# A decoder layer on eight cores: attention scores in 32-row tiles of TensorE, row maxima transposed by TensorE, the last sequence by token halves

**Trace summary.** How to read it: one execution, slowest core, us unless ns; L and a number is a source line. 1 busy time by engine, 2 the same in 40 slices (tenths; PEclk the granted TensorE clock), 3 DMA queues, 4 the chain that set the end, 5 groups by cost and what they waited for, 6 DMA issues and landing times.

```text
span 248.4 us, 5278 instructions; the slowest of 8 cores (246.6 to 248.4 us)
## 1 busy us (share of the span) xinstructions
PE 193.8 (78%) x1836; PEld 150.7 (61%) x1840; DVE 165.7 (67%) x423; ACT 126.8 (51%) x285; POOL 142.0 (57%) x277
## 2 busy tenths in 40 slices
PE   7478668387659939997997997799769989779580
PEld 2266455265457738875975885678557767466270
DVE  4432754149446824886796998289749999887844
ACT  4332235138047625756785873187427788555410
POOL 7446093208917834664884698339527969841402
PEclk9756997979979985999999999589979999999857
DMA  6785869969926990896399299119941102110012
GB/s 151 216 161 110 154 190 117 130 114 121 123 30 137 116 106 7 104 119 76 70 128 193 54 126 122 17 46 131 118 97 53 44 4 67 30 42 1 26 61 84
DMA packets 26473, 23.58 MB, mean 95 GB/s; under 512 B 3238, under 2 KB 24623, under 8 KB 26447
## 3 DMA queue, kind: packets, MB, share of 16 engines
q1 hardware_dynamic: 26127, 22.59, 59.3%
q0 software_dynamic: 320, 0.66, 1.1%
HBM read 6.77 MB, written 2.10 MB: 36 GB/s over the span
## 4 chain that ended last, share of the span: by engine, by line
PE 32%; DMA 25%; SPq 19%; ACT 7%; DVE 7%; issue 6%; POOL 3%; DVEq 0%; POOLq 0%; ACTq 0%
SPq L279 16%; DMA q_stack<-parts 13%; DMA k_stack<-parts 6%; PE ps_head L761 6%; PE ps_st L878 5%; PE ps_max L849 5%; PE ps_av L903 3%; PE ps_tail L943 2%; PE ps_tail L980 2%; PE ps_tail L768 2%; DMA q_stack<-negmax_t 2%; DMA w_raw<-in_weights 2%; PE ps_tail L761 2%; POOL rstd L465 2%; ACT h L548 2%
## 5 line engine op out<-in xcount | busy, mean ns | idle before, releaser
L648 DVE TENSOR_REDUCE rowmax<-ps_max 128x2 f32<-128x512 f32 (+1 forms) x96 | 61.7, 678 | 42.7 <-PE ps_max L849 42.5
L411 POOL TENSOR_SCALAR_AFFINE_SELECT probs<-probs 128x256 f32<-128x256 f32 (+1 forms) x96 | 46.5, 498 | 45.9 <-ACT probs L533 44.9
L533 ACT ACTIVATE probs<-ps_st 128x512 f32<-128x512 f32 x96 | 54.1, 594 | 23.3 <-PE ps_st L878 23.2
L849 PE MATMUL ps_max<-k_stack,q_stack 128*128 128x128 bf16 (+1 forms) x384 | 36.6, 233 | 26.9 <-DMA q_stack<-parts 12.9
L849 PEld LDWEIGHTS ps_max<-k_stack,q_stack 128*128 128x128 bf16 (+1 forms) x384 | 26.4, 104 | 34.2 <-DMA q_stack<-parts 14.2
L878 PE MATMUL ps_st<-q_stack,k_stack 98*128 98x256 bf16 (+1 forms) x256 | 35.7, 264 | 2.8 <-DMA q_stack<-negmax_t 1.7
L465 POOL TENSOR_TENSOR rstd<-vareps,neg_half 128x2 f32<-128x2 f32 x24 | 17.2, 718 | 24.4 <-DVE negmean L717 24.4
L501 ACT ACTIVATE parts<-ps_head,vecs 128x256 bf16<-128x256 f32 x32 | 13.4, 468 | 32.9 <-DMA k_stack<-parts 20.2
L761 PE MATMUL ps_head<-xT_hi,wT_hi 128*128 128x256 f32 x64 | 21.8, 340 | 7.5 <-DVE rest L634 2.8
L903 PE MATMUL ps_av<-probs,v_ext 128*32 128x128 f32 (+1 forms) x512 | 26.6, 337 | 0.0
L878 PEld LDWEIGHTS ps_st<-q_stack,k_stack 98*128 98x128 bf16 x256 | 19.8, 105 | 9.6 <-ACT probs L533 3.4
(11 more groups left out here) (103 smaller groups left out, 416.9 us busy)
## 6 DMA issues: line engine op xcount, KB each, us to landing
q_stack<-parts SPq DMA_DIRECT2D x42, 128.0 KB
k_stack<-parts SPq DMA_DIRECT2D x42, 128.0 KB, 6.6
xT_raw<-in_xT SPq DMA_DIRECT2D x8, 256.0 KB, 4.8
xt<-in_x SPq DMA_DIRECT2D x8, 256.0 KB, 5.5
out<-o_sb SPq DMA_DIRECT2D x8, 256.0 KB, 2.2
w_raw<-in_weights SPq DMA_DIRECT2D x5, 256.0 KB, 4.8
k_stack<-mask_wide SPq DMA_DIRECT2D x3, 256.0 KB, 7.1
q_stack<-parts SPq DMA_DIRECT2D x12, 64.0 KB
```

The costliest lines, as they stand in the source:

```text
L411: pool.affine_select(out=part, in_=part, compare_op=ALU.is_ge, fill=0.0, base=0, pattern=[[0, heads], [1, P]], channel_multiplier=-1).then ...
L533: act.activation(probs[:, g % 2, k % 6, :], ps_st[k % 2][:, :], ACT.Exp, scale=SCALE).then_inc(exp_ok, 1)
L648: dve.tensor_reduce(dst, ps_max[k % 2][:, :].rearrange("p (j c) -> p j c", c=cols), axis=AX.X, op=ALU.max, negate=True).then_inc(max_ok, 1)
L849: last = pe.matmul(ps_max[k % 2][:, P * j:P * j + P], qs[0:depth, r, c, queries], ks[0:depth, r, c, keys], start=True, stop=True)
```

**Starting point.**

| what | before |
|---|---|
| time, median of 3 runs | 249.96 us |
| span of the profiled execution, its slowest core | 248.4 us |
| TensorE matmul busy | 193.8 us (78%) |
| VectorE busy | 165.7 us (67%) |
| GpSimd busy | 142.0 us (57%) |
| ScalarE busy | 126.8 us (51%) |
| moved by transfers | 23.58 MB in 26,473 packets |

**Task.**

```python
# per sequence; split() makes (heads, tokens, 16)
q, k, v = split(x @ Wq.T + bq), split(x @ Wk.T + bk), split(x @ Wv.T + bv)
attn = softmax(where(causal, q @ k.T * 16 ** -0.5, -inf))
x = layernorm(x + merge(attn @ v) @ Wp.T + bp)
s = x @ ctx.T - 1e9 * (~causal)            # 256 x 77
x = layernorm(x + softmax(s) @ ctx)
w = clip(round(Wf / scale), -1, 1)         # scale = max(mean(|Wf|), 1e-5)
x = layernorm(x + x @ (w * scale).T)
```

**Patch.** q and k become float32, and for every sequence but the first are split into a high and a low part of type float32r. Transfers interleave the parts in stacks of 32 rows per head (16 high and 16 low), four heads in the 128 partitions, and a second key stack, k_cross, has the parts exchanged. A score block is the sum of two passes, one over k_stack and one over k_cross. The first sequence takes its scores from the float32 q and k where they lie, in one pass, with q's even heads zeroed in a copy for the odd heads. One step, `s`, makes the score blocks of two heads for the maxima of unit m and, LAG = 5 steps earlier in number, those of unit s for the exponentials; the two heads lie in different quarters of the rows and write different banks. The causal mask and the row maximum are added by further bfloat16 matmuls over a quarter of the rows. The maxima are transposed by TensorE into ps_head and copied to SBUF by ScalarE, with no transfer. There are 8 units per sequence in place of 12. ps_max and ps_st have two banks each, both of which one step uses. The token blocks of xT are exchanged, so that one read takes the three valid blocks of each head. The last sequence's tail goes by halves of 128 tokens in the two banks of ps_max, its transposes work on the sums before normalisation, and mean and scale are applied afterwards. The tail's buffers are three deep in place of two, and every engine's ORDER is new.

```diff
-UNITS = 12
+UNITS = 8
+LAG = 5
+SEQS, WHOLE = 8, 7
+WARM_START = 13
...
+def halves(n, k):
+    return range(2) if n < WHOLE else range(k, k + 1)
...
-        ps_tail, ps_max, ps_st = ([bank(f"{n}{i}") for i in range(2)] for n in ("ps_tail", "ps_max", "ps_st"))
+        ps_tail = [bank(f"ps_tail{i}") for i in range(2)]
+        ps_max, ps_st = bank("ps_max", 2), bank("ps_st", 2)
...
+        def tail_bank(n, k):
+            return ps_tail[n % 2][:, :] if n < WHOLE else ps_max[:, 512 * k:512 * k + E]
...
+            def stack(i, c):
+                n = i + 1
+                sp.wait_ge(full_lo_ok, 2 * i + c + 1)
+                if n - 2 > 0:
+                    sp.wait_ge(mm_st, UNITS * (n - 2) + 4 * c + 4)
+                of = qk_parts[:, (2 * n + c) % 2].bitcast(F32)
+                for a in range(2):
+                    half = slice(64 * a, 64 * a + 64)
+                    for tile, at in ((q_stack, 0), (k_stack, 1)):
+                        sp.dma_start(tile[:, n % 2, c, a, :].bitcast(F32), of[half, at]).then_inc(stack_in[c], D)
+                    for part in range(2):
+                        sp.dma_start(k_cross[part:P:2, n % 2, c, a, :].bitcast(F32), of[half, 1, 1 - part])\
+                            .then_inc(stack_in[c], D)
...
-            def mrow(n, c):
-                sp.wait_ge(mT_ok, 2 * n + c + 1)
-                for t in range(T):
-                    sp.dma_start(stack[n % SBUF][0][KROWS:KROWS + 2, :, c, t * P:(t + 1) * P],
-                                 negmax_t[2 * R * t:2 * R * (t + 1), :]).then_inc(mrow_in[c], D)
...
+            def odd_queries(n, c):
+                if n == 0 and c == 0:
+                    pool.wait_ge(vcst, 16)
+                pool.wait_ge(q_ok, c + 1)
+                pool.tensor_scalar(q_odd[:, c, :], q_all[:, c, :], odd[:, 0:1], None, ALU.mult).then_inc(qB_ok, 1)
+            def low_parts(i, c):
+                b = (2 * (i + 1) + c) % 2
+                pool.wait_ge(full_hi_ok, 2 * i + c + 1)
+                pool.tensor_tensor(out=qk_parts[:, b, :, 1, :], in0=qk_full[:, b], in1=qk_parts[:, b, :, 0, :].bitcast(F32),
+                                   op=ALU.subtract).then_inc(full_lo_ok, 1)
...
+                q_to, k_to = (q_all[:, c, :], k_all[:, c, :]) if n == 0 else (qk_full[:, g % 2, 0, :], qk_full[:, g % 2, 1, :])
+                act.activation(q_to, ps_head[:, 0:S], ACT.Identity, bias=vecs[:, 0, c:c + 1]).then_inc(q_ok, 1)
+                act.activation(k_to, ps_head[:, S:2 * S], ACT.Identity, bias=vecs[:, 1, c:c + 1]).then_inc(kq_ok, 1)
...
+            def nmT(n, c):
                 g = 2 * n + c
                 act.wait_ge(mm_mT, g + 1)
-                if g:
-                    if 2 * ((g - 1) // 2 + 1) > 0:
-                        act.wait_ge(mrow_in[(g - 1) % 2], (2 * ((g - 1) // 2 + 1)) * D)
-                act.activation(negmax_t[:, :], ps_av[:, :].bitcast(BF16)[0:2 * T * R, 0:P], ACT.Copy).then_inc(mT_ok, 1)
+                if g - 1 > 0:
+                    act.wait_ge(mm_st, 4 * (g - 1))
+                act.activation(negmax_t[:, g % 2, :], ps_head[:, :].bitcast(BF16)[:, 0:S], ACT.Copy).then_inc(nmT_ok, 1)
             def exp(n, k):
-                g = (UNITS * n + k) // 6
+                g, r = (UNITS * n + k) // 4, k % 4
                 act.wait_ge(mm_st, UNITS * n + k + 1)
                 if 2 * (g - 1) > 0:
                     act.wait_ge(mm_av, 2 * (g - 1))
-                act.activation(probs[:, g % 2, k % 6, :], ps_st[k % 2][:, :], ACT.Exp, scale=SCALE).then_inc(exp_ok, 1)
+                act.activation(probs[:, g % 2, r].rearrange("p b h q -> p h b q"),
+                               ps_st[:, :].rearrange("p (h b q) -> p h b q", h=2, b=4)[:, :, 0:3], ACT.Exp, scale=SCALE)\
+                    .then_inc(exp_ok, 1)
...
-            def rest_of(n, c):
...
             def max_read(n, k):
-                g, qq, u = (UNITS * n + k) // 6, k % 6 // 3, k % 3
+                g, r = (UNITS * n + k) // 4, k % 4
                 dve.wait_ge(mm_max, UNITS * n + k + 1)
-                if k % 6 == 0:
-                    if g - 1 > 0:
-                        dve.wait_ge(negmax_ok, g - 1)
-                m = rowmax[:, g % 2]
-                dst, cols = (m[:, 0, 4 * qq:4 * qq + 4], P) if u == 0 else (m[:, 1, 4 * qq + 2 * u - 2:4 * qq + 2 * u], S)
-                dve.tensor_reduce(dst, ps_max[k % 2][:, :].rearrange("p (j c) -> p j c", c=cols),
+                if r == 0 and g - 1 > 0:
+                    dve.wait_ge(neg_ok, g - 1)
+                dve.tensor_reduce(rowmax[:, g % 2, r // 2, 2 * (r % 2):2 * (r % 2) + 2, :],
+                                  ps_max[:, :].rearrange("p (h w) -> p h w", h=2)[:, :, 0:3 * P]
+                                  .rearrange("p h (b c) -> p h b c", c=P),
                                   axis=AX.X, op=ALU.max, negate=True).then_inc(max_ok, 1)
+            def least(n, c):
+                g = 2 * n + c
+                dve.wait_ge(max_ok, 4 * g + 4)
+                if g > 0:
+                    dve.wait_ge(negmax_ok, g)
+                by_block = rowmax[:, g % 2].rearrange("p a j b -> p b j a")
+                dve.tensor_tensor(out=negmax[:, :, :, :], in0=by_block[:, 0:3:2], in1=by_block[:, 1:3],
+                                  op=ALU.min).then_inc(neg_ok, 1)
...
+                    dve.wait_ge(rstd_ok[0], upto(n, k))
+                    dve.scalar_tensor_tensor(out=sc[:, b, k, :], in0=logits[:, 0, :], scalar=rstd[:, b, 0, k:k + 1],
+                                             in1=xmask[:, k, :], op0=ALU.mult, op1=ALU.add).then_inc(sc_ok, 1)
...
+            def h2_shifted(i, k):
+                b = WHOLE % NB
+                dve.wait_ge(norm_ok[1], upto(WHOLE, k))
+                dve.wait_ge(wf_sum_ok, 1)
+                dve.scalar_tensor_tensor(out=h2[:, b, k, :], in0=wf_sum[:, :], scalar=shift[:, b, 1, k:k + 1],
+                                         in1=h2[:, b, k, :], op0=ALU.mult, op1=ALU.add).then_inc(h2s_ok, 1)
...
-            def max_unit(n, k):
-            def st(n, k):
...
+                for t in range(T):
+                    last = pe.transpose(ps_head[:, :].bitcast(BF16)[:, t * P:(t + 1) * P], negmax_hl[:, t, :],
+                                        ident_b[:, :])
+                last.then_inc(mm_mT, 1)
+            def scores(i, k):
+                m, s = i, i - LAG
+                has_max, has_st = m < STEPS, s >= 0
+                if has_max:
+                    if m == 0:
+                        pe.wait_ge(masks_ok, MASKS)
+                        for j in range(2):
+                            pe.wait_ge(mask_in[j], D)
+                    if m == 1:
+                        pe.wait_ge(mask_in[2], D)
+                    if m % 4 == 0 and m < UNITS:
+                        pe.wait_ge(kq_ok, m // 4 + 1)
+                    if m % 4 == 0 and m >= UNITS:
+                        pe.wait_ge(stack_in[m // 4 % 2], STACK_DMAS * D * (m // UNITS))
+                    if m % 4 == 2 and m < UNITS:
+                        pe.wait_ge(qB_ok, m // 4 + 1)
+                    if m > 0:
+                        pe.wait_ge(max_ok, m)
+                if has_st:
+                    if s % 4 == 0:
+                        pe.wait_ge(nmT_ok, s // 4 + 1)
+                    if s > 0:
+                        pe.wait_ge(exp_ok, s)
+                late, early, every = slice(0, P), slice(P, S), slice(0, S)
+                def operands(unit, j):
+                    n, c, a = unit // UNITS, unit // 4 % 2, unit // 2 % 2
+                    if n == 0:
+                        at = slice(HW * j, HW * j + (HW if a else DH))
+                        return [((q_odd if a else q_all)[at, c, :], k_all[at, c, :])]
+                    at = slice(HW * j, HW * j + HW)
+                    return [(q_stack[at, n % 2, c, a, :], tile[at, n % 2, c, a, :]) for tile in (k_stack, k_cross)]
+                def row_max(h, j, queries, keys, at, first, q, key, start):
+                    return pe.matmul(ps_max[:, 512 * h + at:512 * h + at + keys.stop - keys.start], q[:, queries],
+                                     key[:, keys], start=start, stop=False, skip_group_check=True)
+                def row_mask(h, j):
+                    at = slice(HW * j, HW * j + HW)
+                    out_blocks = ps_max[:, 512 * h:512 * h + 3 * P].rearrange("p (b c) -> p b c", c=P)[:, 0:3:2, :]
+                    return pe.matmul(out_blocks, mask_rows[at, 0, :], mask_rows[at, 1, :].unsqueeze(1)
+                                     .to_broadcast([HW, 2, P]), start=False, stop=True, skip_group_check=True)
+                def score(h, j, keys, queries, at, first, q, key, start):
+                    return pe.matmul(ps_st[:, 512 * h + at:512 * h + at + queries.stop - queries.start], key[:, keys],
+                                     q[:, queries], start=start, stop=False, skip_group_check=True)
+                def passes(call, unit, pairs, left, right, at, first, i):
```

(191 more changed lines are left out.)

706 lines of the change are left out of this document (323 added, 383 removed), and 38 rows, old and new, of the table ORDER.

**Estimate beforehand.** Bounds: the score operands' transfers and issuing queue until about 50 us, then a nearly full TensorE from 100 us. Sum: 250 - 33 (idle) + 10 (score matmuls) - 4 (last sequence in halves) = 223 us, range 207 to 241.

**After the run.** The edit saved 12.1% of the run time.

The changed kernel takes 219.84 us (median of 4 runs, 219.1 to 221.01), the kernel before 250.56 us beside it; the recorded ratio is 0.8787, 95% interval 0.8712 to 0.8862. The forecast was 223 us, between 207 and 241.

The account below looks back on a forecast made before the run.

Parts of the forecast that it names:

- The operand path holds the chain: Transfers of stacks and their issuing queue hold the chain until about 50 us; removing first-sequence path, broadcast masks, row-maxima transfers: minus 33 us.
- The transfers leave the chain: Stack transfers: 8 issues of 0.6 us a chunk remain, about 10 us a sequence against some 24 us of TensorE.
- VectorE's wider reads of the maxima: On VectorE, 64 wider maxima cost about what 96 did; it also loses 13.9 us of remainders.
- The score matmuls grow from 65 to 75 us: TensorE scores: 640 matmuls become 1,408, 10 us more if two heads in different row quarters overlap.
- row tiles that do not overlap: Likeliest slower case: 1,408 score matmuls at 0.1 us, 76 us more, 289 us total; slower by over 1% had chance 0.10.
- The last sequence in halves gives 4 us: Last 35 us, TensorE busy for 20.7: taking the last sequence in halves shortens part of it, put at 4 us.
- Each step waits for the maxima before it: Second risk, in score steps: no second buffer for the previous step's maxima; other work stands between most steps; no size given.

**Why the prediction was right in its sum, and where its steps missed.**

The kernel is faster mainly because the transfers that fill the score stacks no longer decide when TensorE can go on. This is shown from both sides. In the kernel before, leaving out the refills of five of the eight sequences, with every compute instruction kept, takes 251.1 us to 229.34. In the changed kernel the same cut, of the same 7.87 MB, changes nothing: 220.01 against 219.84. And putting the first sequence's scores, which now come straight from q and k, back behind stacks makes it 240.07. TensorE's time without work (idle, or on idle matmuls that only keep the clock up) fell from 68.7 to 38.5 us, and its work stayed at 180: the measured gain of 30.7 us is waiting that went. In the span, the first exponential starts 12.2 us earlier; from the first to the last it takes 160.2 us and not 169.8; and the last sequence's tail behind it is 7.8 us shorter, which is not the transfers' doing but that of taking it by halves of 128 tokens.

- *The operand path holds the chain, and its removal gives back what TensorE idled from 20 to 215 us, 33 us.* Right in its effect: the idle matmuls counted with the idle time, 30.2 us came back over the whole span. (The seven windows of that stretch add to 159.7 us of busy time, not the 161.7 that the prediction used; the idle time was 35.3 us.) One reading was too narrow: it took the stretch from 100 us on as nearly full, and two of the windows there are not so full (start:end and length in us; busy us and count of TensorE, its weight loads, VectorE, ScalarE and GpSimd; granted clock, DMA share, GB/s):

```profile
130.00:160.00 30.00, 24.81 (x289) 21.11 (x282) 22.59 (x55) 16.72 (x39) 19.48 (x36) 0.94 0.80 107
160.00:190.00 30.00, 25.49 (x268) 20.45 (x266) 22.30 (x57) 17.11 (x40) 17.50 (x37) 0.89 0.60 88
```

- *The transfers leave the chain because their issues take about 10 us a sequence against some 24 us of TensorE.* The outcome is right, the reason does not carry it. SyncE's queue issued 138 transfers for the stacks of eight sequences before (masks aside), 17 a sequence, and 112 for seven after, 16 a sequence, at 0.6 us each: the same account of 10 us holds for the kernel in which they did set the pace. What the traces show to be different is a landing of 2.4 us in place of 6.6, a first sequence without stacks, and a queue that no longer stands waiting for the row maxima (54.9 us before; 85.7 us without the refills, so this alone is hardly it). Which of these it takes was not tried.
- *VectorE's wider reads of the maxima cost what the narrower ones did.* Right: 60.6 us against 61.7.
- *The score matmuls grow from 65 to 75 us, if row quarters overlap.* The condition held, and decides everything: with all scores in one quarter of the rows a step takes 2.55 us at the full clock and not 0.79, and the kernel 502.21 us. The prediction's price for row tiles that do not overlap, 0.1 us a matmul, was near (2.55 / 22 is 0.116), and its 289 us for that case are far too low, as the granted clock fell to 0.60 as well. The sizes were too high, and the difference too large. Adding up the times from each TensorE matmul's start to the next, without the idle time, the scores take 56.0 us before, 53.0 in the kernel before without the refills (at a mean clock of 0.96, as after) and 59.2 after: 3 to 6 us more. The price of 0.05 us a matmul, read from the attention matmuls in column tiles, is 0.036 us (0.79 / 22); and at 0.05 the 1,408 matmuls are 70 us, not 75. The Trainium skill, on the page TensorEngine Tiling (Array Packing), section Tiling Modes, says of tiles that they work independently, weight loads and matmuls both. The trace agrees, with 3.2 times from four quarters.
- *The last sequence in halves gives 4 us.* The mechanism is right and the term was half of what it measured. From the last exponential's start to the end it is 30.8 us and was 38.6, and with the tail whole again it is 38.8, in a kernel of 231.37 us.
- *Each step waits for the maxima before it, with other work between most steps.* Named as a risk, and not priced. From 25 to 35 us there is hardly any other work, and the new order puts idle matmuls there. Without the 39 idle matmuls between score steps the clock is 0.72 from 20 to 70 us, and the kernel takes 230.17 us: 10.3 us of the gain hang on them. "The default state is throttled, and activity releases the throttle", says the Trainium skill, on the page TensorE: Matmul & The Clock Gate, section Part 1: The HAM clock gate. These rows agree; with all scores in one quarter of the rows TensorE was busy for 100 of 100 us and was granted 0.55: there the measurement differs from that sentence, and it decides.

The single prices, 21.8 us (the refills, in the kernel before), 20.2 (the first sequence by stacks again), 11.5 (the last tail whole again) and 10.3 (no idle matmuls between steps), add to far more than the 30.7 us of the whole. They are no parts of one sum: in each of these pairs the slower kernel also has the lower granted clock (0.897, 0.912, 0.938 and 0.903 on the slowest core; the faster kernels 0.959 and 0.966), so that a wait is paid for a second time in TensorE's work. In two terms, the forecast had waits down by 37 us (33 and 4) and work up by 10; measured, waits went down by 30.2 us and work up by 0.6. The two misses, 6.8 and 9.4 us, nearly cancel, and that the sum came within 3.2 us is in part luck. The second miss is put down to the clock: against the kernel before without the refills, at about the same clock, TensorE's work did grow by 10.2 us (180.3 less 170.1), 6 of it in the scores, and 9.6 us of it the shorter waits gave back. The stretch from the first to the last exponential shows both: 169.8 us before, 150.8 without the refills, 160.2 after the change. How much of the 30.7 us the new orders of the other engines bring by themselves was not tried.

**What to carry to other kernels.**

To see whether transfers set the pace of a kernel, leave them out with every compute instruction kept, and make the same cut after the change. Neither the busy share of the busiest engine (78% here), nor the bytes, nor the number of issues told it: the refills of five sequences were 7.87 MB in both kernels and went through a queue of 16 or 17 issues a sequence, and were worth 21.8 us in one and nothing in the other. Where the contraction is short, two passes in row quarters can cost little more than one long pass, as long as neighbours in the order lie in different quarters (53 to 56 us of scores before, 59 after); and gaps that cannot be filled with work early on may be worth filling with idle matmuls.

**What the runs showed of the hardware.**

- TensorE without a gap, 100 of 100 us, was granted 0.55 of the clock while its score steps ran in one quarter of the rows; over that whole execution it was busy for 98% at a mean clock of 0.601. With the same matmuls spread over four quarters the clock was 1.00 from 20 to 160 us. What it did before the clock fell was such steps, with next to no idle time between them: from 25 to 37 us it was busy for 11.88 of 12 us, and from 37 to 100 us for 63.00 of 63 us at the lower level. Why the clock differs is open.
- A transfer of 128 KB into a stack took 6.6 us to land before and 2.4 us after, when the DMA engines' share from 20 to 70 us was 0.45 in place of 0.9. The pieces were no larger: the same 7.87 MB of refills went in 8,640 packets before (26,473 less 17,833) and in 8,960 after (20,962 less 12,002). Why they land sooner was not tried.
